# A two-layer block of attention, experts and ternary weights: the spread of linear attention over the expert loop, and where the further blocks are decided

## The chip, the cores and the metric

The kernel runs on the 8 cores of one Trainium2 chip. Cores 0 to 3 take the first of two batches, 4 to 7 the second; a core computes layer 0 for all 1024 tokens of its batch and, in layer 1, the outputs of a quarter of them. No data passes between cores. The time is that of the slowest core, in microseconds of the device. Before: 747.32 us, the median of three runs (745.37 to 749.23).

## What is computed

```python
x = L0_attn_x                                    # (2, 1024, 512)
xn = layernorm(x)
s = linear_attention(xn)       # 16 heads of 32, RoPE, elu + 1, running sums over chunks of 64, gate, projection
g = silu(shared(xn) + experts(xn))   # 32 experts of 512x256, 6 per token by grouped top-k; relu^2; two shared halves
x = x + s * g
xn = layernorm(x)
s = attention(xn)              # causal softmax, 32 heads of 16, 8 key heads
g = silu(ffn(xn))              # 512 -> 2048 -> 512, weights quantised to -1, 0, 1
x = x + s * g
```

The quantisation compares each weight with 0.7 times the mean magnitude of its whole matrix, so every element of `w1` and `w2` (4 MB each) has to be read and summed before the first can be quantised.

## The kernel before, in words

The program is a row of blocks with a barrier of all engines between them: layer norm, `route_and_shared`, `experts_and_attention`, a branch on the number of further blocks, `gate_attention`, and then layer 1. Each block holds one hand-written list of instructions per engine; engines meet only at semaphores, and each runs its list in order.

`route_and_shared` picks the experts of each token, makes the lists of tokens by expert (a block holds up to 256 tokens of one expert; an expert with more gets further blocks), computes the shared half, and splits the five projection matrices of attention into float16 high and low halves. ScalarE scales and rounds (L380, L382), GpSimd subtracts (L418).

`experts_and_attention` runs 32 experts, one iteration each. SP loads an expert's weights (1 MB) three ahead. GpSimd gathers the tokens' rows (L737), two halves of 128 an expert, and adds the results into DRAM with an indirect scatter-add (L748), which waits until the scatter-adds of the expert before have landed. TensorE turns the rows (L1053), multiplies up and down in three float16 products each (L61 to L63), and ScalarE and VectorE split, square, and scale. Woven between are the steps of linear attention: `attend(j, s)` is step s (0 to 7) of token tile j (0 to 7), `step(t)` gives the t-th of 65 such steps, two in every iteration and one behind the loop. Steps 2, 3, 4 project q, k, v; 5 projects the output of the tile before; 6 turns q; 7 and 0 add outer products to the state, 1 forms the numerator. GpSimd computes sines (L757) and a low half (L762) in them. In the same iterations SP loads a 128x512 piece of `w1` or `w2`, and ScalarE sums its magnitudes (L855), 32 pieces in all; and the input `x`, whose place held the attention's gate, is loaded again tile by tile (L714).

Then all engines read `more_count` (L2173) and branch over `further_experts`, which is not run with these inputs (L2176). `gate_attention` loads the sums (L1186), takes their sigmoid on ScalarE (L1225), and on VectorE multiplies attention by the sums (L1192) and the sigmoid (L1197), adds to `x` (L1201), and takes moments (L1205, L1207). Its VectorE list staggers three tiles, so that neighbouring instructions are independent.

## Time and profile before

| | us |
|---|---|
| median of the runs | 747.32 |
| profiled execution, its own time | 746.65 |
| its span, slowest core (6) | 744.9 |
| spans of the other cores | 731.4 to 741.7 |
| TensorE busy | 586.5 (79%) |
| VectorE, ScalarE, GpSimd busy | 445.9, 371.7, 296.3 |
| expert loop, first matmul to last down matmul | 120.15 to 496.39 |
| end of that to the start of layer 1's layer norm | 496.39 to 546.53 |

The span runs from the first to the last instruction of the core; the execution's own time is 1.75 us longer. Times in the rows are microseconds from the span's start. PE is TensorE, DVE VectorE, ACT ScalarE, POOL GpSimd; SPq and PEldq are what the sequencers of SP and TensorE did. The clock is TensorE's granted one as a share of 2.4 GHz.

### The profile page before, as it was taken

The numbers are of one execution on the slowest core, as the hardware profiler recorded it, in microseconds if no ns is written. First come the engines' busy times: TensorE is split into PE (matmuls) and PEld (weight loads), VectorE is DVE, ScalarE is ACT, GpSimd is POOL, SyncE is SP. The second block draws the span as 40 slices with busy tenths as digits, with TensorE's granted clock in tenths as the row PEclk, the third lists the DMA queues.
The fourth block names the chain that finished last, engine by engine and source line by source line (L and its number), as shares of the span: only waits on it lengthen the run. The fifth ranks groups of instructions, "written<-read, shape, count | busy, mean of one in ns | idle before, by whom it ended". The sixth has DMA issues, their size and how long they took to land. (4 is left out here: it accounts for less than half of the span.)

```text
span 744.9 us, 11885 instructions; the slowest of 8 cores (731.4 to 744.9 us)
## 1 busy us (share of the span) xinstructions
PE 586.5 (79%) x4541; PEld 366.6 (49%) x4541; DVE 445.9 (60%) x773; ACT 371.7 (50%) x531; POOL 296.3 (40%) x231
## 2 busy tenths in 40 slices
PE   0599975699899898896979989962027988969997
PEld 0467432475465655554646665630023775534453
DVE  5583992557557465464555566630778696867423
ACT  1545453673756546465555655730344373244772
POOL 0343456447448446475383875643032003200000
PEclk9789996999999999999998999995556999998998
DMA  7589303478899979899988899854356600010000
GB/s 231 153 266 281 114 1 99 137 163 195 188 247 191 227 182 202 223 197 208 225 168 230 175 254 237 172 100 56 117 171 227 230 11 5 1 58 2 4 2 29
DMA packets 44367, 111.34 MB, mean 149 GB/s; under 512 B 8464, under 2 KB 9104, under 8 KB 39952
## 3 DMA queue, kind: packets, MB, share of 16 engines
q1 hardware_dynamic: 29968, 75.90, 32.8%
q0 software_dynamic: 14336, 34.61, 26.2%
q8 instruction: 38, 0.62, 0.4%
q14 instruction: 25, 0.20, 0.1%
HBM read 88.05 MB, written 21.92 MB: 148 GB/s over the span
## 5 line engine op out<-in xcount | busy, mean ns | idle before, releaser
L748 POOL DMA_INDIRECT sum_scratch<-ex_y,m_places x64 | 111.3, 1739 | 141.5 <-issue 111.2
L737 POOL DMA_INDIRECT ex_xg<-rows_scratch,m_tokens x64 | 81.9, 1279 | 21.2 <-issue 14.5
L889 DVE COPY ex_xT<-bank 128x1024 f16<-128x1024 f16 x32 | 22.1, 692 | 110.5 <-PE bank L1053 104.0
L882 DVE SCALAR_TENSOR_TENSOR ex_wl<-m_ex_stage,ex_wh 128x2048 f16<-128x2048 f32 x32 | 73.2, 2288 | 3.8 <-ACT ex_wh L796 3.8
L61 PE MATMUL bank<-ex_xT,ex_wh 128*128 128x256 f16 x256 | 73.9, 289 | 1.7 <-ACT ex_relu L808 0.9
L62 PE MATMUL bank<-ex_xT,ex_wh 128*128 128x256 f16 x256 | 73.8, 288 | 0.0
L63 PE MATMUL bank<-ex_xT,ex_wl 128*128 128x256 f16 x256 | 73.6, 287 | 0.0
L796 ACT ACTIVATE ex_wh<-m_ex_stage 128x2048 f16<-128x2048 f32 x32 | 60.9, 1904 | 13.1 <-DMA m_ex_stage<-in_WE 8.3
L1053 PE MATMUL bank<-m_ident,ex_xg 128*128 128x128 f16 x512 | 41.0, 225 | 29.7 <-DMA ex_xg<-rows_scratch,m_tokens 24.1
L1883 DVE TENSOR_REDUCE m_mx<-bank 128x1 f32<-128x512 f32 (+2 forms) x96 | 48.3, 552 | 19.8 <-PE bank L1975 15.2
L802 ACT ACTIVATE ex_xT<-bank 128x1024 f16<-128x1024 f16 x32 | 32.6, 1019 | 54.1 <-PE bank L1053 50.9
L1053 PEld LDWEIGHTS bank<-m_ident,ex_xg 128*128 128x128 f16 x512 | 33.8, 101 | 37.8 <-DMA ex_xg<-rows_scratch,m_tokens 26.9
L1860 ACT ACTIVATE m_stage<-bank 128x1024 f32<-128x1024 f32 (+3 forms) x64 | 41.0, 650 | 22.0 <-PE bank L1995 14.6
L825 ACT ACTIVATE ex_y<-bank,ex_gate 128x512 f32<-128x512 f32 x32 | 21.9, 684 | 59.3 <-PE bank L63 55.0
L61 PE MATMUL bank<-ex_wh,ex_hh 128*128 128x512 f16 x128 | 48.7, 380 | 0.4 <-ACT ex_y L825 0.4
L62 PE MATMUL bank<-ex_wl,ex_hh 128*128 128x512 f16 x128 | 48.5, 379 | 0.0
L63 PE MATMUL bank<-ex_wh,ex_hl 128*128 128x512 f16 x128 | 48.5, 379 | 0.0
L61 PE MATMUL bank<-m_la_parts,m_xhl 128*128 128x512 f16 x96 | 37.4, 389 | 13.6 <-POOL la_v L773 13.6
L62 PE MATMUL bank<-m_la_parts,m_xhl 128*128 128x512 f16 x96 | 37.4, 390 | 0.0
L63 PE MATMUL bank<-m_la_parts,m_xhl 128*128 128x512 f16 x96 | 37.3, 389 | 0.0
L911 DVE TENSOR_SCALAR ex_y<-bank,ex_gate 128x512 f32<-128x512 f32 x32 | 23.9, 748 | 21.1 <-DMA sum_scratch<-ex_y,m_places 15.4
L2008 PE MATMUL bank<-m_stage,m_vg 128*32 128x32 f32 (+7 forms) x512 | 30.1, 308 | 4.9 <-ACT m_stage L1860 4.4
(300 smaller groups left out, 1510.3 us busy)
## 6 DMA issues: line engine op xcount, KB each, us to landing
m_ex_stage<-in_WE SPq DMA_DIRECT2D x34, 1024.0 KB
m_x<-in_x SPq DMA_DIRECT2D x16, 256.0 KB, 6.4
la_side<-in_w1T SPq DMA_DIRECT2D x16, 256.0 KB
la_side<-in_w2T SPq DMA_DIRECT2D x16, 256.0 KB
m_stage<-in_w1T SPq DMA_DIRECT2D x4, 1024.0 KB, 10.8
m_stage<-in_w2T SPq DMA_DIRECT2D x4, 1024.0 KB, 12.9
rows_scratch<-ln_xt SPq DMA_DIRECT2D x8, 256.0 KB, 2.1
sum_scratch<-rt_acc SPq DMA_DIRECT2D x1, 2048.0 KB, 7.6
```

The costliest lines, as they stand in the source:

```text
L61: pe.matmul(out, w_hi, x_hi, start=start, stop=False, **kw)
L62: pe.matmul(out, w_hi, x_lo, start=False, stop=False, **kw)
L63: return pe.matmul(out, w_lo, x_hi, start=False, stop=stop, **kw)
L737: pool.indirect_dma_start(xg[:, t % XR, :], None, m.rows_dram, bass.IndirectOffsetOnAxis(ap=m.tokens[:, t:t + 1], axis=0)).then_inc(gather ...
L748: pool.indirect_dma_start(m.sum_dram, bass.IndirectOffsetOnAxis(ap=m.places[:, at:at + 1], axis=0), y[:, i % 2, half, :], None, compute_op ...
L796: act.activation(wh[:, i % WR, :], stage[:, i % SR, :], ACT.Copy, scale=WS).then_inc(w_hi, 1)
L802: act.activation(*turned_tile(i, 0), ACT.Copy).then_inc(evacuated[0], 1)
L882: dve.scalar_tensor_tensor(wl[:, i % WR, :], stage[:, i % SR, :], WS, wh[:, i % WR, :], ALU.mult, ALU.subtract).then_inc(w_lo, 1)
L1053: mm = pe.transpose(to[:, a, c, :], x[:, at:at + P], m.ident16[:, :])
L1860: act.activation(pexp[:, u % 2, :, 0:n].rearrange("p (s h) n -> p s h n", s=2), m.bank[:, at:at + 2, 0:2 * n].rearrange("p s (h n) -> p s ...
L1883: dve.tensor_reduce(to, m.bank[:, max_bank(u), 0:n], AX.X, ALU.max).then_inc(max_done, 1)
L2008: mm = pe.matmul(m.bank[32 * r:32 * r + 32, OUT + g % 2, i * QT:QN], m.vg[:, i, g, :], pexp[:, u % 2, r, 0:QN - i * QT], start=(i == 0), s ...
```

## The change

Four things are changed together.

- The 64 slots of the loop (two an iteration) now hold 48 steps of attention instead of 64; `steps(slot)` deals them out. The other 17 (`REST`) stand behind the loop, and from the eleventh of them on one tile is gated after each step. The separate block `gate_attention` is gone: the sums are loaded into the experts' weight stage, the sigmoids go beside them in a ring of four, and a tile's gating is one chain on VectorE, tile after tile.
- The read of `more_count`, the branch and `further_experts` (with a weight stage of its own) stand ahead of `experts_and_attention`.
- The magnitudes of `w1` are summed in `route_and_shared`, in eight pieces of 128x1024 that go through the free places of the shared weights; the loop sums only `w2`, one piece in every second iteration.
- The reload of `x` follows the tiles' gates wherever they now fall; the last tiles are reloaded behind the loop.

```diff
@@ route_and_shared @@
+            def side_load(n):
+                if n >= RING:
+                    sp.wait_ge(side_used, n - RING + 1)
+                half = slice(n % 2 * DC // 2, (n % 2 + 1) * DC // 2)
+                sp.dma_start(side(n), m.ternary[n // 2][:, half]).then_inc(side_loaded[n % RING], 16)
...
+            sp.wait_ge(down_done, NS * BT)
+            for n in range(SIDES):
+                side_load(n)
             sp.wait_ge(stores, 48)
...
+            for n in range(SIDES):
+
+                act.wait_ge(side_loaded[n % RING], 16 * (n // RING + 1))
+                act.activation(side(n), side(n), ACT.Abs, accum_out=m.side_sums[:, 0, n:n + 1]
+                               ).then_inc(side_used, 1)
@@ experts_and_attention @@
-        SIDES = 2 * PIECES * DC
-        X_AFTER = 5
+        SIDES = PIECES * DC
+        STEPS, REST = 8 * NB + 1, 17
+        GATE_AT = REST - NJ + 1
...
+        def steps(slot):
+
+            return range(slot * (STEPS - REST) // (2 * n), (slot + 1) * (STEPS - REST) // (2 * n))
...
-            for j in range((n - 1 - X_AFTER) // 4 + 1, NJ):
+            late = [j for j in range(NJ) if gated_in(j) + 3 >= n]
+            for j in late[:-1]:
                 reload(j)
+            sp.wait_ge(w_hi, n)
+            sp.wait_ge(w_lo, n)
+            for half in range(BT):
+                sp.wait_ge(summed[half], 16 * n)
+            for j in range(NJ):
+                sp.dma_start(sums[:, j, :], m.sum_dram[j * P:(j + 1) * P]).then_inc(m.x_loaded[j], 16)
+            reload(late[-1])
...
-                attend(*step(2 * i))
-                attend(*step(2 * i + 1))
+                for u in steps(2 * i):
+                    attend(*step(u))
+                for u in steps(2 * i + 1):
+                    attend(*step(u))
             add_results(n - 1)
+            for u in range(STEPS - REST, STEPS):
+                attend(*step(u))
...
+            def gate_tile(j):
+
+                dve.wait_ge(m.x_loaded[j], 48)
+                dve.wait_ge(o_biased, j + 1)
+                dve.tensor_tensor(m.la_s(j), m.la_s(j), sums[:, j, :], ALU.mult).then_inc(scaled, 1)
+                dve.wait_ge(sig_done, j + 1)
+                dve.wait_ge(scaled, j + 1)
+                dve.tensor_tensor(m.la_s(j), m.la_s(j), sig[:, j % SIG, :], ALU.mult).then_inc(x_gated, 1)
+                dve.wait_ge(x_gated, j + 1)
+                dve.tensor_tensor(m.x[:, j, :], m.x[:, j, :], m.la_s(j), ALU.add).then_inc(x_added, 1)
+                if j < NJ - LATE_TILES:
+                    dve.wait_ge(x_added, j + 1)
+                    dve.bn_stats(stats[:, j, :], m.x[:, j, :]).then_inc(stats_done, 1)
+                    dve.wait_ge(stats_done, j + 1)
+                    dve.bn_aggr(m.moments[:, j, :], stats[:, j, :])
...
+            for k in range(REST):
+                attend(*step(STEPS - REST + k))
+                if k >= GATE_AT:
+                    gate_tile(k - GATE_AT)
+            gate_tile(NJ - 1)
@@ program @@
                 route_and_shared(nc, m)
-                experts_and_attention(nc, m)
 
                 count = nc.values_load(m.more_count[0:1, 0:1])
                 with nc.If(count > 0):
                     further_experts(nc, m, "fx", range(E, NB_ALL))
                 nc.end_ifs()
-            gate_attention(nc, m)
+                experts_and_attention(nc, m)
```

ScalarE at the end of `route_and_shared`, before: the last scaling and rounding of a projection, the last sigmoid, and then the loop's first instructions.

```order
L380 ACTIVATE m_la_parts<-m_la_parts 128x2048
L382 ACTIVATE m_la_parts<-m_la_parts 128x2048
L395 ACTIVATE m_x<-bank,rt_cols 128x4x128
L242 UNCONDITIONAL_BRANCH
L790 UNCONDITIONAL_BRANCH
L796 ACTIVATE ex_wh<-m_ex_stage 128x2048
```

And now: of the eight passes over `w1` (`rt_wh` and `rt_wl` are their places) the last three, the read and the branch. The next rows of its list are those of `further_experts`.

```order
L415 ACTIVATE rt_wl,m_side_sums<-rt_wl 128x1024
L415 ACTIVATE rt_wh,m_side_sums<-rt_wh 128x1024
L415 ACTIVATE rt_wl,m_side_sums<-rt_wl 128x1024
L242 UNCONDITIONAL_BRANCH
L2195 TENSOR_LOAD m_more_count
L2198 COMPARE_AND_BRANCH
L1355 UNCONDITIONAL_BRANCH
```

Eight passes, the read and the branch have moved in between the last sigmoid and the loop.

GpSimd at the end of the loop, before: gathers, the last scatter-adds (`sum_scratch`), between them the one low half (`la_aol`) of attention.

```order
L757 TENSOR_TENSOR la_t<-la_a,m_la_sin 128x16x16 x2
L762 TENSOR_TENSOR la_aol<-la_ag,la_aoh 128x512
L737 DMA ex_xg<-rows_scratch,m_tokens 128x544 x2
L748 DMA sum_scratch<-ex_y,m_places 1152x512 x8
L762 TENSOR_TENSOR la_aol<-la_ag,la_aoh 128x512
L748 DMA sum_scratch<-ex_y,m_places 1152x512 x2
L631 UNCONDITIONAL_BRANCH
```

And now, with sines (`la_t`) and low halves:

```order
L788 DMA sum_scratch<-ex_y,m_places 1152x512 x6
L797 TENSOR_TENSOR la_t<-la_a,m_la_sin 128x16x16 x2
L788 DMA sum_scratch<-ex_y,m_places 1152x512 x2
L797 TENSOR_TENSOR la_t<-la_a,m_la_sin 128x16x16 x2
L802 TENSOR_TENSOR la_aol<-la_ag,la_aoh 128x512
L788 DMA sum_scratch<-ex_y,m_places 1152x512 x2
L797 TENSOR_TENSOR la_t<-la_a,m_la_sin 128x16x16 x4
L802 TENSOR_TENSOR la_aol<-la_ag,la_aoh 128x512 x2
L648 UNCONDITIONAL_BRANCH
```

Before the last two experts' scatter-adds stand sines too, and behind the last ones those of tile 7 and two more low halves.

VectorE behind the last expert, before: low half and result of the expert, attention's last gating and bias, the sum of the magnitudes, the end of the block.

```order
L903 TENSOR_TENSOR ex_hl<-ex_relu,ex_hh 128x512
L911 TENSOR_SCALAR ex_y<-bank,ex_gate 128x512
L981 TENSOR_TENSOR la_ag<-bank,m_x 128x512
L911 TENSOR_SCALAR ex_y<-bank,ex_gate 128x512
L986 SCALAR_TENSOR_TENSOR m_la_parts<-bank,m_la_rows 128x512
L1037 TENSOR_REDUCE m_magnitude<-m_side_sums 128x2
L631 UNCONDITIONAL_BRANCH
L2173 TENSOR_LOAD m_more_count
L2176 COMPARE_AND_BRANCH
```

And now, from the first of the 17 steps' map on (`la_f`) to the second gated tile (`la_S` is the state, L1100 to L1110 the gating of a tile):

```order
L996 SCALAR_TENSOR_TENSOR la_f<-la_f,la_t 128x512
L1044 SCALAR_TENSOR_TENSOR m_la_parts<-bank,m_la_rows 128x512
L996 SCALAR_TENSOR_TENSOR la_f<-la_f,la_t 128x512
L1013 TENSOR_TENSOR la_S<-bank,m_la_mask 128x4x128
L1015 TENSOR_TENSOR la_S<-bank,m_la_mask 128x4x4
L1100 TENSOR_TENSOR m_la_parts<-m_la_parts,m_ex_stage 128x512
L1103 TENSOR_TENSOR m_la_parts<-m_la_parts,m_ex_stage 128x512
L1105 TENSOR_TENSOR m_x<-m_x,m_la_parts 128x512
L1108 BN_STATS ex_xg<-m_x 128x6
L1110 BN_AGGR m_moments<-ex_xg 128x2
L1013 TENSOR_TENSOR la_S<-bank,m_la_mask 128x4x128
L1015 TENSOR_TENSOR la_S<-bank,m_la_mask 128x4x4
```

The first tile's gating stands behind the state of tile 7, and the second behind the next step.

## Rows read from the trace of the kernel before

**Rows 1.** The page's first line: span, instructions, cores.
```profile
span 744.9 us, 11885 instructions; the slowest of 8 cores (731.4 to 744.9 us)
```

**Rows 2.** Stretches: busy us (x instructions) by engine, granted clock, DMA share, GB/s.
```profile
147.00:496.00 349.00, 313.76 (x2211) 204.33 (x2212) 203.91 (x325) 199.73 (x288) 202.10 (x149) 0.96 0.87 200
496.00:547.00 51.00, 5.78 (x15) 1.85 (x14) 21.16 (x40) 8.31 (x14) 8.46 (x9) 0.58 0.39 78
```

**Rows 3.** Waits of 150 to 490, TensorE: waiter, releaser, total us, times, longest.
```profile
PE bank L1053 <- DMA ex_xg<-rows_scratch,m_tokens: 24.1, 11, 3.7
```

**Rows 4.** GpSimd in order of time: start, us, what [idle before]; last row: all scatter-adds.
```profile
264.76 1.63 POOL L748 DMA_INDIRECT sum_scratch<-ex_y,m_places  x1 [7.33 <-issue]
...
503.15 1.56 POOL L748 DMA_INDIRECT sum_scratch<-ex_y,m_places  x1 [0.31 <-issue]
504.16 1.74 POOL L762 TENSOR_TENSOR la_aol<-la_ag,la_aoh 128x512 f16<-128x512 f32 x1
...
510.95 1.56 POOL L748 DMA_INDIRECT sum_scratch<-ex_y,m_places  x1 [0.30 <-issue]
...
L748 POOL DMA_INDIRECT sum_scratch<-ex_y,m_places x64: 1562/1620/3712, 151.3 to 510.9; - x64
```

**Rows 5.** The tail: GpSimd's drain by line, then SP and VectorE in order of time.
```profile
L631 POOLq DRAIN  x1: 3500/3500/3500, 516.6 to 516.6; - x1
...
521.02 7.09 SPq L1186 DMA_DIRECT2D ga_sums<-sum_scratch  x8
...
525.41 1.34 DVE L1192 TENSOR_TENSOR m_la_parts<-m_la_parts,ga_sums 128x512 f32<-128x512 f32 x2 [13.45 <-DMA ga_sums<-sum_scratch]
...
530.88 0.69 DVE L1205 BATCH_NORM_STATS2 ga_stats<-m_x 128x6 f32<-128x512 f32 x1
531.60 0.18 DVE L1207 BATCH_NORM_AGGREGATE m_moments<-ga_stats 128x2 f32<-128x6 f32 x1
...
546.53 0.69 DVE L138 BATCH_NORM_STATS2 ln_stats<-m_x 128x6 f32<-128x512 f32 x1 [1.76 <-PEq L2180]
```

**Rows 6.** Ahead of the loop by engine; then TensorE's read and branch by line.
```profile
115.45 0.67 ACT L395 ACTIVATE m_x<-bank,rt_cols 128x512 f32<-128x512 f32 x1
...
115.62 4.06 POOL L418 TENSOR_TENSOR m_la_parts<-m_la_parts 128x2048 f16<-128x2048 f32 x1 [4.02 <-ACT m_la_parts L382]
...
120.15 0.61 PE L61 MATMUL bank<-m_la_parts,m_xhl 128*128 128x512 f16 x1 [13.62 <-POOL la_v L773]
...
L2173 PEldq TENSOR_LOAD <-m_more_count x1: 488/488/488, 520.4 to 520.4; - x1
...
L2176 PEldq COMPARE_BRANCH  x1: 3780/3780/3780, 521.0 to 521.0; - x1
```

**Rows 7.** Group of Abs in the loop; DMA queue and issues of 150 to 490.
```profile
L855 ACT ACTIVATE la_side<-la_side 128x512 f32<-128x512 f32 x32 | 19.9, 621 | 0.0
...
q1 hardware_dynamic: 9282, 38.93, 37.8%
...
la_side<-in_w1T SPq DMA_DIRECT2D x14, 256.0 KB
```

**Rows 8.** TensorE in order of time, around the end of the last expert.
```profile
495.80 0.38 PE L62 MATMUL bank<-ex_wl,ex_hh 128*128 128x512 f16 x1
496.01 0.38 PE L63 MATMUL bank<-ex_wh,ex_hl 128*128 128x512 f16 x1
...
505.95 0.61 PE L61 MATMUL bank<-m_la_parts,la_aoh 128*128 128x512 f16 x1 [9.56 <-POOL la_aol L762]
506.35 0.63 PE L62 MATMUL bank<-m_la_parts,la_aoh 128*128 128x512 f16 x1
```

**Rows 9.** TensorE's groups of 120 to 497: x count, busy us, mean ns, idle before.
```profile
L62 PE MATMUL bank<-m_la_parts,m_xhl 128*128 128x512 f16 x96 | 37.4, 390 | 0.0
...
L1093 PE MATMUL bank<-la_v,la_f 64*128 64x129 f32 x128 | 18.5, 284 | 1.6 <-DVE la_S L957 1.5
L1110 PE MATMUL bank<-la_S,la_qT 128*64 128x132 f32 x128 | 13.0, 282 | 0.0
```

More of the change, by code:

```diff
@@ L300, in route_and_shared @@
         g_mm, g_sig = sem("g_mm"), sem("g_sig")
+        side_loaded, side_used = [sem(f"side_loaded{i}") for i in range(RING)], sem("side_used")
         w_hi, w_lo = sem("w_hi"), sem("w_lo")
@@ L692, in step, with gated_in @@
             return divmod(t + 5, 8)
+        def steps(slot):
+            return range(slot * (STEPS - REST) // (2 * n), (slot + 1) * (STEPS - REST) // (2 * n))
+        def gated_in(j):
+            return next((s // 2 for s in range(2 * n) if 8 * j + 5 in steps(s)), n)
         block = ctx.enter_context(nc.Block())
@@ L851, in side_sum @@
             def side_sum(s):
-                w, k = divmod(s, SIDES // 2)
                 act.wait_ge(side_loaded[s % 2], 16 * (s // 2 + 1))
-                act.activation(side[:, s % 2], side[:, s % 2], ACT.Abs, accum_out=m.side_sums[:, w, k:k + 1]
+                act.activation(side[:, s % 2], side[:, s % 2], ACT.Abs, accum_out=m.side_sums[:, 1, s:s + 1]
                                ).then_inc(side_used, 1)
@@ L870, in _ @@
                     relu_of(i + 1)
-                attend(*step(2 * i))
+                for u in steps(2 * i):
+                    attend(*step(u))
                 if i + 1 < n:
@@ L874, in _, with sigmoid @@
                 results(i)
-                attend(*step(2 * i + 1))
-                side_sum(i)
+                for u in steps(2 * i + 1):
+                    attend(*step(u))
+                if i % 2:
+                    side_sum(i // 2)
+            def sigmoid(j):
+                act.wait_ge(m.x_loaded[j], 48)
+                if j >= SIG:
+                    act.wait_ge(x_gated, j - SIG + 1)
+                act.activation(sig[:, j % SIG, :], sums[:, j, :], ACT.Sigmoid).then_inc(sig_done, 1)
+            for k in range(REST):
+                attend(*step(STEPS - REST + k))
+                if k >= GATE_AT:
+                    sigmoid(k - GATE_AT)
+            sigmoid(NJ - 1)
         @block.vector
@@ L1029, in _ @@
                     split(i + 2)
-                attend(*step(2 * i))
+                for u in steps(2 * i):
+                    attend(*step(u))
                 if i + 1 < n:
@@ L1033, in _ @@
                 results(i)
-                attend(*step(2 * i + 1))
-            attend(*step(2 * n))
-            dve.wait_ge(side_used, SIDES)
-            dve.tensor_reduce(m.magnitude[:, :], m.side_sums[:, :, :], AX.X, ALU.add)
+                for u in steps(2 * i + 1):
+                    attend(*step(u))
+            def gate_tile(j):
[12 more added lines that the diff above has]
+                    dve.bn_aggr(m.moments[:, j, :], stats[:, j, :])
+            dve.wait_ge(side_used, SIDES)
+            dve.tensor_reduce(m.magnitude[:, 0:1], m.side_sums[:, 0, 0:2 * PIECES], AX.X, ALU.add)
+            dve.tensor_reduce(m.magnitude[:, 1:2], m.side_sums[:, 1, 0:SIDES], AX.X, ALU.add)
+            for k in range(REST):
+                attend(*step(STEPS - REST + k))
+                if k >= GATE_AT:
+                    gate_tile(k - GATE_AT)
+            gate_tile(NJ - 1)
         @block.tensor
@@ L1163, in _ @@
                     turn(i + 2, 1)
[L1164 removed]
+                for u in steps(2 * i):
+                    attend(*step(u))
                 down(i)
[L1166 to L1229 removed]
@@ L1232, in further_experts @@
+                for u in steps(2 * i + 1):
+                    attend(*step(u))
+            for u in range(STEPS - REST, STEPS):
+                attend(*step(u))
 def further_experts(nc, m, tag, blocks):
```

78 lines of the change are left out of this document (16 added, 62 removed).

## The prediction

> **What bounds the kernel now.** I read the page's span first [rows 1], then the busy time by stretch, the waits of the expert loop, the order of time at its two seams, and last the groups of TensorE. By stretch, the loop (147 to 496) has TensorE busy 313.8 of 349 us with the DMA engines at 0.87; the tail (496 to 547) has TensorE busy 5.8 of 51 us at a mean granted clock of 0.58 [rows 2]. A second hole lies ahead of the loop, 13.6 us of TensorE [rows 6]. The reader is to see two resources near their limit in the loop, and none in the tail.
>
> In the loop TensorE is held up mostly by gathers: 24.1 us in all, 11 times [rows 3]. GpSimd issues gather and scatter-add in one queue, and a scatter-add waits until the one before has landed: the one at 264.76 found the engine idle for 7.33 us. Behind the last expert, with little other traffic, scatter-adds of one half are 7.8 us apart (503.15, 510.95) [rows 4]. First scatter to last, the loop runs at (510.9 - 1.9 - 151.3) / 31 = 11.5 us an expert (the last is a second half, 1.9 behind the first).
>
> The tail is serial: last down matmul at 496.4 [rows 8], last scatter issued until 512.5, GpSimd's drain from 516.6 to 520.1, `more_count` read, sums loaded from 521.02, gating on VectorE from 525.41, layer norm from 546.53 [rows 4, 5]. So it lasts 50.1 us, of which gating takes 19.4.
>
> **Part A: w1 magnitudes and the decision, before the loop.** ScalarE's last sigmoid there ends at 116.12, GpSimd's last low half at 119.68, and this one opens the loop [rows 6]. Now ScalarE has eight Abs over 128x1024 behind its sigmoids. Over 128x512 one takes 0.62 [rows 7]; twice that, 1.24 us, is taken for 128x1024 with its read of the accumulator. Back to back that ends at 116.1 + 8 x 1.24 = 126.0. But the ring holds four: the eighth load is issued when the fourth Abs is done, at 121.1. A 256 KB load of the sums lands 4.4 us after its issue [rows 5], and 512 KB I take as 5.4 (4.4 if size costs nothing, 6.5 if it queues behind the three loads ahead). Then 121.1 + 5.4 + 1.24 = 127.7: +8.0, ends +6.4 and +9.4.
>
> The decision (read and branch) sat in the tail, where the sums' load, issued by SP at once, hid the other engines' part. Reading costs 0.49, and TensorE's branch over the experts' code that is not run took 3.78 us [rows 6], while SP, which had little code to pass, issued its load 0.1 us behind the read [rows 5]. Now nothing runs beside it: TensorE's first projection waits for all of it. 0.49 + 3.78 + 0.3 of barrier = +4.6; ends +0.5 and +5.6. The Trainium skill ("Runtime: NRT & Kernel Launch", Instruction fetch mechanics) says that a taken branch to code outside the small window fetched ahead must first fetch its page; the 3.78 us agree with it, and by the page it moves along with the branch, where whoever counts SP's row alone gets some 4 us less. **A = +12.6** (+6.9 to +15).
>
> **Part B: the tail.** Sixteen of the 64 steps that the slots held now follow the last expert (the seventeenth was there before): two tiles of attention less the three projections of a tile 8 that doesn't exist. They are in program order ahead of the gating: the first gated tile stands behind step 10 of 17 on VectorE. I follow the chain in the clock of before:
> - Output projection of tile 5 waits for its low half on GpSimd, behind the scatter-adds of expert 30. In before this half runs at 504.16 and takes 1.74, and the projection starts at 505.95 [rows 4, 8]. Now k's sines go ahead of it, taken at 1.6, a little under that half: 507.6.
> - TensorE is then just out of a wait: its matmuls last 0.61 to 0.63 from 505.95 on and 0.38, 0.21 apart, at 495.80 [rows 8]: 1.2 GHz in place of 2.4, or 0.43 from start to start for 512 columns. Twelve: 5.2 us, to 512.8.
> - Bias and map on VectorE, 0.69 each for 512 columns [rows 5]: 514.2. Two outer products at 18.5 / 16 = 1.16, two state copies at about 0.9, the numerator at 13.0 / 8 = 1.6 [rows 9]: 519.9. Division about two VectorE passes, 1.3, and four transposes about half a pair of outer products, 0.65: 521.9.
> - q, k and v of tile 7: the first at 1.2 GHz (5.2), two at 2.4 (2.6 each). The group's mean of 390 ns at 0.38 for a fast and 0.63 for a slow one [rows 8, 9] says that some 4 in 96 of each kind were slow, a dozen in all: those behind the one long wait. k is there at 529.7; bias, sines, both rotations with v's bias between, relu and exp (2 x 0.62), the output projection of tile 6 (2.6), bias, map: 537.7; outer product and state: 539.8.
> - From there VectorE is the bound. Sums and sigmoids are long there. A gated tile is now one chain, each instruction waiting for the one before: 3 x 0.72 + 0.72 + 0.1 = 3.0 (the 0.72 is BATCH_NORM_STATS to its successor [rows 5]), 2.2 for the two without moments: 22.4; plus 3.4 of attention's own state, division, gating and bias. The last projection (5.2, slow) lies under tiles 4 and 5. So 565.6, and 1.8 to the layer norm as before: 567.4 in place of 546.5.
>
> **B = +20.9**, though the drain (3.5) and the decision are gone: they are not late any more, attention is. From below +13, if bubbles that I counted overlap; from above +32 (rival 2).
>
> **Part C: the loop.** TensorE loses, a tile, 48 matmuls at 0.215 (10.3, the spacing of rows 8), 2 x 1.16, 1.6 and two sets of transposes at about 0.65: 15.6; two tiles less 36 matmuls (7.7): 23.5 us. If all other waits stay, that is the gain; 25.5 if a tenth of the gathers' waits goes with it. But TensorE is only one of two near limits. Half the magnitudes' loads leave too: 14 x 256 KB in 150 to 490; on a queue that takes 37.8% of these 340 us for 38.93 MB [rows 7] that is 3.7 MB x 3.3 us = 12 us of DMA work, which is the gain if DMA is the limit. If only the landing of scatter-adds is, it is small, -4 or so. I take **C = -18**, 0.58 us an expert: 10.9 us, near the middle of 12 and 23.5.
>
> **Sum.** +12.6 + 20.9 - 18 = +15.5. Profiled execution: span 744.9 to 760.4, its run 746.65 to 762.2; the median of the runs shown is 0.7 above that run: **763 us**.
>
> **Rivals.** (1) *The loop does not follow.* The gathers' wait takes the place of TensorE's work, C = -4. For it: the 7.33 us at 264.76. Against: pairs of light and heavy experts alternate, so TensorE does bound some. 763 + 14 = 777.
> (2) *Every burst of the tail is slow.* The projections of tile 7 and 6 come after waits of some us; if k, v and the output projection too go at 1.2 GHz, +7.8, and small matmuls +3: 774. For it: the slow ones from 505.95 on and clock 0.58 over the tail. Against: one dozen slow of 288. The Trainium skill's rule in "TensorE: Matmul & The Clock Gate", HAM oscillation, is this rival: short bursts between long waits each start at the low clock.
> (3) *The tail is hidden.* If the chain to step 10 takes no longer than the scatter-adds, gating starts when the sums land, 516.6 + 4.4 = 521.0, and ends with 25.8 + 1.8 at 548.6: B = +2, 744. It would need 19 us less than I count.
> (4) *Faster.* In the loop the lighter traffic shortens the landing of scatter-adds, and the expert's pace falls to 10.2, between 11.5 and the 7.8 of the quiet end: C = -41, 740. It decides from 10.4 an expert, where C eats A + B = 33.5. For it: 7.8 is far below 11.5. Against: TensorE alone would need (313.8 - 23.5) / 31 = 9.4, and had gaps besides.
> (5) *The move costs no entry.* If Abs and branch lie beside other work, A = +1: 751. GpSimd's 119.68 leaves only 3.6 us to ScalarE, so no.
>
> **From this the numbers.** Forecast 0.50 (its own range 756 to 771), rival 1 0.18, 2 0.12, 3 0.05, 4 0.09, 5 0.06. Range 747 to 777. What a measurement tells from no change is about 0.5%, 3.7 us: faster 0.10, same 0.08, slower 0.82.
>
> **What would show it.** Loop opened at about 132 (first projection) and not 120; TensorE idle over 20 us ahead of it; 10.9 us between scatter blocks; last down matmul near 491; then about 43 us to the first gated tile and 26 to the last, and the sums landed well before the first. I am wrong if the loop's pace is under 10.4, or if the first gated tile waits for the sums and not for the order on VectorE.

## The result, and the profile after

The changed kernel took 769.28 us (median of 4 runs, 768.91 to 772.4) where the kernel before, in the same session, took 748.28 (745.37 to 755.83). The ratio is 1.0263, with a 95% interval of 1.0168 to 1.0358: slower, though the interval leaves open whether by as much as 2%; the time is above the forecast of 763, inside its range. Executions in which one die was disturbed (its cores longer, at a lower clock) are left out of every ratio and mean difference here, and where too few others were left no ratio is given.

The profiled execution took 769.61. Its slowest core was core 7 (before, core 6). The page's first line, then two stretches of that core with the columns of [rows 2]:

```profile
span 767.6 us, 11863 instructions; the slowest of 8 cores (751.9 to 767.6 us)
...
149.00:506.00 357.00, 307.99 (x2148) 200.61 (x2146) 190.96 (x300) 194.17 (x256) 195.68 (x146) 0.93 0.81 187
506.00:570.00 64.00, 34.62 (x163) 19.59 (x160) 43.88 (x77) 14.30 (x25) 14.83 (x15) 0.78 0.25 58
```

Against [rows 2], both limits of the loop are less used (TensorE 307.99 of 357 us, DMA 0.81 and not 0.87), and its granted clock fell from 0.96 to 0.93. A loop in which TensorE, VectorE, ScalarE and the DMA engines have all become freer and that is hardly shorter points to a chain of waits; the experiments have to show which. The tail has grown from 51 to 64 us.

One core is a poor ruler here, since the slowest is another one in nearly every execution. So I read the same three seams in the order of time of each core, and take the mean of the eight: the first projection (entry), the last down product, the first instruction of the second layer norm.

| mean of 8 cores, us | entry | loop | tail | rest | span |
|---|---|---|---|---|---|
| before | 118.8 | 372.0 | 50.6 | 196.4 | 737.8 |
| after | 133.5 | 361.9 | 66.4 | 197.9 | 759.6 |
| measured difference | +14.7 | -10.1 | +15.8 | +1.5 | +21.8 |
| predicted | A +12.6 | C -18 | B +20.9 | 0 | +15.5 |

The entry, in order of time on core 7: ScalarE (first and last Abs and its idle times), SyncE, GpSimd, TensorE, and then TensorE's branch by its line. They answer to [rows 6]:

```profile
116.13 1.05 ACT L415 ACTIVATE rt_wh<-rt_wh 128x1024 f32<-128x1024 f32 x1
...
122.17 1.06 ACT L415 ACTIVATE rt_wh<-rt_wh 128x1024 f32<-128x1024 f32 x1 [1.79 <-DMA rt_wh<-in_w1T]
...
125.94 1.06 ACT L415 ACTIVATE rt_wl<-rt_wl 128x1024 f32<-128x1024 f32 x1 [2.61 <-DMA rt_wl<-in_w1T]
...
128.47 1.06 ACT L415 ACTIVATE rt_wl<-rt_wl 128x1024 f32<-128x1024 f32 x1
129.43 0.19 ACT L415 ACTIVATION_READ_ACCUMULATOR rt_wl<-rt_wl 128x1 f32 x1
133.43 1.91 ACT L840 ACTIVATE ex_wh<-m_ex_stage 128x2048 f16<-128x2048 f32 x1 [3.81 <-issue]
...
120.41 0.37 SPq L343 DMA_DIRECT2D rt_wl<-in_w1T  x1
...
115.73 4.07 POOL L435 TENSOR_TENSOR m_la_parts<-m_la_parts 128x2048 f16<-128x2048 f32 x1 [4.02 <-ACT m_la_parts L394]
...
135.25 0.61 PE L61 MATMUL bank<-m_la_parts,m_xhl 128*128 128x512 f16 x1 [28.62 <-issue]
...
L2198 PEldq COMPARE_BRANCH  x1: 4681/4681/4681, 130.5 to 130.5; - x1
```

GpSimd is done at 119.80, as before; ScalarE is done at 129.6. It waited 1.79 us for the fifth load and 2.61 us for the sixth, and the last two sums then follow with hardly a gap, the eighth from 128.47, though its load was issued at 120.41. Then comes the branch, and TensorE has been idle for 28.6 us.

The waits of the loop (150 to 495, core 7; waiter, releaser, total, times, longest) answer to [rows 3]:

```profile
PE bank L1135 <- DMA ex_xg<-rows_scratch,m_tokens: 34.7, 14, 4.9
PE bank L1175 <- DVE la_S L1015: 5.3, 2, 2.8
...
POOL sum_scratch L788 <- issue: 107.3, 52, 8.7
...
DVE ex_y L969 <- DMA sum_scratch<-ex_y,m_places: 19.7, 7, 5.6
ACT ex_y L869 <- DMA sum_scratch<-ex_y,m_places: 18.4, 5, 5.0
```

TensorE's wait for gathered rows went up from 24.1 to 34.7 us in nearly the same stretch: nearly 11 us of what the thinner attention freed on it came back as a longer wait. In the mean of the eight cores (140 to 475) it rose from 20.4 to 32.0 us. The tail, in order of time on core 7 (TensorE, GpSimd, SyncE, VectorE), answers to [rows 5, 8]:

```profile
511.18 0.61 PE L61 MATMUL bank<-m_la_parts,la_aoh 128*128 128x512 f16 x1 [2.98 <-POOL la_aol L802]
...
525.50 0.38 PE L61 MATMUL bank<-m_la_parts,m_xhl 128*128 128x512 f16 x1
...
509.38 1.74 POOL L802 TENSOR_TENSOR la_aol<-la_ag,la_aoh 128x512 f16<-128x512 f32 x1
...
514.71 1.58 POOL L788 DMA_INDIRECT sum_scratch<-ex_y,m_places  x1 [0.27 <-issue]
...
526.92 4.00 SPq L766 DMA_DIRECT2D m_ex_stage<-sum_scratch  x8
...
541.01 0.17 DVE L1015 TENSOR_TENSOR la_S<-bank,m_la_mask 128x16 f32<-128x16 f32 x1
541.09 0.69 DVE L1100 TENSOR_TENSOR m_la_parts<-m_la_parts,m_ex_stage 128x512 f32<-128x512 f32 x1
...
567.38 0.69 DVE L1105 TENSOR_TENSOR m_x<-m_x,m_la_parts 128x512 f32<-128x512 f32 x1
569.86 0.69 DVE L138 BATCH_NORM_STATS2 ln_stats<-m_x 128x6 f32<-128x512 f32 x1 [1.79 <-PEq L2202]
```

The first gated tile (541.09) has no idle time ahead of it but VectorE's own attention work: the sums, asked for from 526.92 to 530.3, took at most 6.1 us each to land, so they were there by 536.4. So the order on VectorE bounds the tail, not the scatter-adds.

The row at 525.50 is the first projection of tile 7, at 0.38 us a matmul. That is so on core 7 alone: on the seven others the first 4 to 7 of these twelve matmuls took about 0.63, as here on core 0, and the next 24 (k and v) were fast on every core.

```profile
509.37 0.63 PE L61 MATMUL bank<-m_la_parts,m_xhl 128*128 128x512 f16 x1
```

### The profile page after: what moved, and what is told of

Same layout as the page of the kernel before. It is cut to its first block and busy times, and to the rows that moved or that the text cites. A ratio compares the mean times of both kernels' runs of the same rounds, so it can differ in the third digit from the quotient of the medians.

```text
span 767.6 us, 11863 instructions; the slowest of 8 cores (751.9 to 767.6 us)
## 1 busy us (share of the span) xinstructions
PE 598.9 (78%) x4541; PEld 372.4 (49%) x4541; DVE 448.7 (58%) x774; ACT 372.0 (48%) x514; POOL 291.4 (38%) x230
## 5 line engine op out<-in xcount | busy, mean ns | idle before, releaser
L777 POOL DMA_INDIRECT ex_xg<-rows_scratch,m_tokens x64 | 76.8, 1200 | 20.3 <-issue 14.0
L61 PE MATMUL bank<-ex_xT,ex_wh 128*128 128x256 f16 x256 | 77.5, 303 | 2.1 <-issue 1.0
L62 PE MATMUL bank<-ex_xT,ex_wh 128*128 128x256 f16 x256 | 77.2, 302 | 0.0
L63 PE MATMUL bank<-ex_xT,ex_wl 128*128 128x256 f16 x256 | 76.7, 299 | 0.0
L1135 PE MATMUL bank<-m_ident,ex_xg 128*128 128x128 f16 x512 | 41.6, 227 | 41.7 <-DMA ex_xg<-rows_scratch,m_tokens 34.7
L840 ACT ACTIVATE ex_wh<-m_ex_stage 128x2048 f16<-128x2048 f32 x32 | 61.0, 1905 | 19.5 <-DMA m_ex_stage<-in_WE 15.5
L61 PE MATMUL bank<-m_la_parts,m_xhl 128*128 128x512 f16 x96 | 37.1, 387 | 28.6 <-issue 28.6
L62 PE MATMUL bank<-ex_wl,ex_hh 128*128 128x512 f16 x128 | 50.2, 392 | 0.0
L63 PE MATMUL bank<-ex_wh,ex_hl 128*128 128x512 f16 x128 | 50.2, 392 | 0.0
L797 POOL TENSOR_TENSOR la_t<-la_a,m_la_sin 128x256 f32<-128x256 f32 x32 | 27.4, 1001 | 22.2 <-DVE la_a L977 22.2
## 6 DMA issues: line engine op xcount, KB each, us to landing
m_stage<-in_w2T SPq DMA_DIRECT2D x4, 1024.0 KB, 15.8
```

Source lines behind the costliest of these rows:

```text
L61: pe.matmul(out, w_hi, x_hi, start=start, stop=False, **kw)
L62: pe.matmul(out, w_hi, x_lo, start=False, stop=False, **kw)
L63: return pe.matmul(out, w_lo, x_hi, start=False, stop=stop, **kw)
L777: pool.indirect_dma_start(xg[:, t % XR, :], None, m.rows_dram, bass.IndirectOffsetOnAxis(ap=m.tokens[:, t:t + 1], axis=0)).then_inc(gather ...
L797: ins = pool.tensor_tensor(out[:, :, r, :], heads[:, :, 1 - r, :], sn, ALU.mult)
L840: act.activation(wh[:, i % WR, :], stage[:, i % SR, :], ACT.Copy, scale=WS).then_inc(w_hi, 1)
```

## The experiments

All differences are to the kernel before, measured in the same minutes. The loop column is the mean of 8 cores of one profiled execution, so a difference of 2 or 3 us in it can be chance; the two columns behind it are means over the executions that were compared, of the eight cores and of the slowest one, as differences to before.

| run | what | loop | cores' mean | slowest | ratio (95%) |
|---|---|---|---|---|---|
| e1 | w1 alone | 372.2 | +9.7 | +16.7 | 1.0234 (1.0182 to 1.0286) |
| e2 | decision alone | 369.4 | +1.8 | +3.2 | 1.0048 (1.0009 to 1.0087) |
| e3 | after, full rate | 367.0 | +13.6 | +18.1 | 1.0307 (1.0251 to 1.0364) |
| e6 | after again | 359.6 | +20.8 | +24.6 | 1.0326 (1.0248 to 1.0403) |
| e4 | after, half rate | 359.1 | +69.6 | +72.9 | 1.0984 (1.0922 to 1.1046) |
| e8 | after, filled | 368.3 | +27.0 | +31.3 | 1.0408 (1.0338 to 1.0478) |
| e5 | after, two sums | 347.2 | +7.4 | +13.7 | none |
| e7 | best of | 368.8 | -0.2 | -0.3 | 0.9997 (0.9956 to 1.0038) |
| e9 | e7 with two sums | 371.2 | -2.1 | +4.5 | 1.0063 (1.0013 to 1.0113) |
| e10 | e9 at 3/4 | 360.5 | +12.7 | +16.4 | 1.0225 (1.0172 to 1.0279) |
| e11 | e9, early weights | 363.5 | -4.9 | -2.6 | none |
| e12 | e7, early weights | 369.9 | +1.6 | +3.6 | 1.0054 (1.0017 to 1.0091) |

### The parts ahead of the loop: e1 and e2

e1 takes only the first part of the change over:

```diff
+            for n in range(SIDES):      # routing: eight sums of w1
...
+                act.activation(side(n), side(n), ACT.Abs, accum_out=m.side_sums[:, 0, n:n + 1]
...
-                side_sum(i)                # the loop: sums of w2 alone
+                if i % 2:
+                    side_sum(i // 2)
```

> The kernel before, with the magnitudes of w1 alone moved into routing, and the loop over the experts summing w2 in every second expert; attention's rate, the decision and the gating as before. Theory A (the price at the entry stands by itself): the last sum of w1 ends some 8 us after the end of GpSimd's last split, so the loop opens 8 to 10 us later (mean of the cores 127 to 129 us instead of 118.8); the loop is as long as before within 2 us, since these loads and sums lie beside other work; total +7 to +9 us, about 756. Theory B (the sums of w1 burdened the loop's DMA queues): the entry is as in A, but the loop is 4 to 8 us shorter, so that some of the 10 us that the loop gained in the changed kernel comes from here; total +0 to +4 us, about 750.

Measured: entry 128.7, loop 372.2, cores' mean +9.7. That is theory A: at the full rate, halving the loop's magnitude loads gave the loop nothing. The total missed both theories, since the slowest core is +16.7: the loops of single cores ran from 363 us (core 1) to 383 (core 4).

e2 moves only the decision (and gives the block that is not run a weight stage of its own):

```diff
-                experts_and_attention(nc, m)
                 count = nc.values_load(m.more_count[0:1, 0:1])
                 ...
                 nc.end_ifs()
+                experts_and_attention(nc, m)
```

> The kernel before, with the decision on the further blocks alone moved ahead of the experts; rate, w1 and the gating block as before. Theory A: the read of the count and the branch stand exposed ahead of the loop, +4 to +5 us, and behind the loop only about 1 us comes back, since the way from GpSimd's drain (3.5 us from 516.6) to the loads of the sums (521.0) stays; total +3 to +4 us, about 751.5. Theory B: behind the loop as much comes back as the entry costs, total within 1 us of before, about 748.

Measured: entry 123.6 (+4.8), tail 47.6 where the profile of before has 50.6, cores' mean +1.8, slowest core +3.2. Entry and total are theory A's. The tail cannot decide between them: e1, which still has the decision behind the loop, shows 47.6 too, so these 3 us need not be the decision's, and the 50.6 of before may be on the high side. The entries add up: +9.9 and +4.8 are the +14.7 of the changed kernel.

### The rate: e3, e6 and e4

```diff
-        STEPS, REST = 8 * NB + 1, 17
+        STEPS, REST = 8 * NB + 1, 1      # e3; in e4: 33
...
```

(in e3 the eight tiles are then gated one after the other behind the last step)

> The changed kernel with the rate of attention put back: 64 of the 65 steps run in the loop, one behind it, then the eight tiles are gated one after the other in the experts' block; entry as in the changed kernel. Theory A (the rate made the 10 us that the loop gained, and the late tiles the 16 us of the tail): the entry stays at 133.5 us in the mean, the loop is back at 370 to 374 us, the tail from the last down product to the second layer norm falls to 45 to 50 us (51 before; the drain and the barrier between experts and gating are gone); total +8 to +13 us over before, about 758. Theory B (the loop gained by the other parts of the change, not by the rate): the loop stays at 362 us, total about 0 to +3 us, about 749.

> The changed kernel itself, to have it on the chip and in the minutes of the other runs of this call. Theory A (the parts add up): entry 133 to 134 us, loop 361 to 363 us, tail 66 us in the mean of the cores, total +19 to +25 us over the kernel before. Theory B (the 10 us by which its loop was shorter than before was one run's luck with the granted clock): the loop comes out at 366 us or more.

> The changed kernel at half the rate: 32 steps of attention in the loop and 33 behind it, gating beside the last. Theory A (the loop is paced by the chain of scatter-adds and gathers as soon as TensorE has less to do): a second quarter taken off TensorE brings the loop less than the first did, 3 to 6 us (loop 356 to 359 us), and 16 more steps behind the loop cost 2.2 us each (35.5 us for the 16 steps up to the first gated tile in the changed kernel), so the tail is some 100 us; total +28 to +34 us over the changed kernel, about 800. Theory B (TensorE's work paces the loop at every rate): the second quarter brings 10 us or more again, total +20 to +25 us over the changed kernel, about 791.

Measured: the loop is 367.0 us at the full rate, 359.6 at three quarters (361.9 in the first profile), 359.1 at half. The first quarter brings 5 to 7 us, the second 0.5 to 3: theory A of e4, and more sharply than it said. e3's 367.0 lies between its two theories (370 to 374, and 362): of the 10 us that the loop had gained, the rate made 5 to 7 by these profiles and the rest of the change, or chance, the others. But e3's profiled execution was its quickest (mean of its cores 742.5, of the compared ones 748.5), so its loop is too short here and the share of the rate too small. An estimate from the mean differences (+13.6, +20.8 and +69.6), less those of the other seams in the profiles, gives the first quarter some 13 us and the second 0.6: the rate alone can account for the whole gain, and the second quarter is worth next to nothing either way. The tail is 45.6 in e3, 66.4 and 66.8 at three quarters, 115.6 at half: 16 late steps cost 21 us, the next 16 cost 49, where e4's expectation had 35.5 and so a total of 28 to 34 us over the changed kernel; it came to 49. Why late steps get dearer was not taken apart. Repeated, the changed kernel gave an entry of 132.9 us and a ratio of 1.0326 where it first had 1.0263.

What became of TensorE's time is in its stretch from 140 to 490 (columns of [rows 2]) and in its waits from 140 to 475. First the kernel e4, core 0:

```profile
140.00:490.00 350.00, 272.89 (x1949) 182.27 (x1948) 172.67 (x263) 187.45 (x240) 185.72 (x134) 0.90 0.78 191
...
PE bank L1135 <- DMA ex_xg<-rows_scratch,m_tokens: 68.4, 21, 7.9
POOL sum_scratch L788 <- issue: 122.5, 52, 8.2
```

and the changed kernel again (e6), core 7:

```profile
140.00:490.00 350.00, 299.38 (x2131) 196.24 (x2130) 192.27 (x301) 193.14 (x252) 201.05 (x148) 0.94 0.81 194
...
PE bank L1135 <- DMA ex_xg<-rows_scratch,m_tokens: 33.8, 16, 5.5
```

From three quarters to half TensorE is 26 us less busy and waits 35 us longer for gathered rows (in the mean of the eight cores 31.5 and 64.0). The granted clock goes along: 0.974 before, 0.95 after, 0.91 at half (means of the cores). Lighter work makes longer gaps, and behind them the same matmuls take longer.

### Is TensorE's own work worth anything? e8

```diff
+                    for _ in range(6):
+                        pe.matmul(m.bank[:, TURN, 0:250], m.ident16[:, :], m.xh[:, 0, 0:250], ...)
                     pe.wait_ge(gathered[t % XR], 16 * (t // XR + 1))
```

> The changed kernel with six matmuls of 250 columns added for each expert, ahead of TensorE's wait for the gathered rows; their result is overwritten. At full clock they take 0.62 us an expert, 20 us over the loop, about what the thinned attention took off TensorE (the estimate was 0.58 us an expert), and none of the work that it took off the other engines. Theory A (TensorE has that time to spare, since it waits for gathered rows 34.7 us in all; the rows' arrival is the pace): the waits for rows fall by about as much as the filler takes and the loop stays within 3 us of the changed kernel's. Theory B (TensorE's own work still sets the pace wherever it does not wait, so that what it was relieved of is what the loop gained): the loop grows by 10 to 20 us, back to 372 us or more.

Measured: the loop is 368.3 us, 6.4 to 8.7 longer than the changed kernel's two profiles, between the theories. TensorE's waits for rows fell only to 29.3 us on core 7 (33.8 in e6; in the mean of the cores from 31.5 to 24.3), while the filler took this much there (group by line: count, busy, mean ns):

```profile
L1132 PE MATMUL bank<-m_xhl,m_ident 128*128 128x250 f16 x192 | 26.1, 273 | 0.8 <-DVE ex_xT L947 0.8
```

So some 20 to 26 us of TensorE's time move the loop by some 7.5: between three and four tenths. About 7 us were taken out of the waits for rows and about 7.5 were added to the loop. The reading that experts which wait for rows take the filler for nothing and the others pay for it fits this but was not checked expert by expert, nor was it shown that attention taken out is exchanged at the same rate.

### Is it the chain of scatter-adds? e5

```diff
-                        pool.wait_ge(summed[half], 16 * i)
+                    if i >= 2:
+                        pool.wait_ge(summed[i % 2][half], 16 * (i // 2))
-                    pool.indirect_dma_start(m.sum_dram, ...
+                    pool.indirect_dma_start((m.sum_dram, m.sum_odd)[i % 2], ...
```

> The changed kernel with two buffers of sums in DRAM: experts of even number scatter-add into the one, those of odd number into the other, so that a scatter-add waits for the one two experts back (with one buffer, for the one just before). The second buffer is neither cleared nor added to the result; its share of the sums is left out. Theory A (the chain of scatter-adds through GpSimd's queue is what holds the loop's pace once TensorE has less to do, the queue standing 107.6 us before scatter-adds and the gathers behind them coming late, 34.7 us on TensorE): the waits of TensorE for gathered rows fall below 10 us and the loop gets 5 to 10 us shorter than the changed kernel's, 352 to 357 us in the mean of the cores. Theory B (the chain has slack, and the gathers are late for the load on the DMA queues): the wait before scatter-adds moves to the landing of other transfers, and the loop stays within 3 us of the changed kernel's.

This kernel's second buffer is left out of the result, so its total is not that of a whole kernel; its loop can be compared. Measured: the loop is 347.2 us against 359.6 in e6, 12 less, more than theory A said. On core 1 (140 to 475):

```profile
ACT ex_wh L842 <- DMA m_ex_stage<-in_WE: 29.9, 8, 7.5
PE bank L1137 <- DMA ex_xg<-rows_scratch,m_tokens: 11.8, 9, 3.2
POOL sum_scratch L789 <- issue: 6.5, 24, 0.3
POOL sum_odd_scratch L789 <- issue: 6.3, 22, 0.5
```

GpSimd's standing before scatter-adds has nearly gone (107.3 us in the changed kernel on core 7, 12.8 here), and with it most of TensorE's waits for gathers: in the mean of the cores 31.5 us in e6 and 8.6 here. Only the buffer of a scatter-add and what it waits for were changed, so at this rate the gathers were late because they stood in GpSimd's queue behind a scatter-add that waited for the one before it. What is late next is in the first row: the experts' weights, 29.9 us on ScalarE, where core 1 of e6 has 7.5.

### Towards a kernel that beats both: e7, e9, e10, e11, e12

e7 keeps what cost nothing: full rate, gating in the experts' block, decision first, all magnitudes in the loop. It also takes the last thing ahead of the loop [rows 6] from GpSimd:

```diff
-            for s in range(LA_WEIGHTS):          # GpSimd
+            for s in range(LA_WEIGHTS - 1):
...
+            dve.tensor_tensor(m.la_half(last, 1), m.la_parts[:, last + 1], m.la_half(last, 0), ALU.subtract)
```

> Meant to beat both: the full rate with the gating in the experts' block (no drain and barrier between them), the decision ahead of the experts, all magnitudes in the loop as before, and the last split of the attention weights (4.06 us on GpSimd, the last thing ahead of the loop in the kernel before) given to VectorE. Theory A (the seams add up): the entry is that of the decision alone, 123.6 us, less about 2 us, so 121 to 122 us; the loop 367 to 372 us; the tail 45 to 46 us, as in the changed kernel at full rate; total -4 to +1 us against before, about 741 where before has 743. Theory B (the slowest core decides, and its loop is lengthened by stretches of low clock whatever the seams do): the mean of the cores falls by 2 to 4 us, the slowest core does not follow, total +1 to +6 us.

Measured: entry 121.6, loop 368.8, tail 47.8, all at or near theory A (the tail 2 us above it); ratio 0.9997. No difference to before can be told.

e9 adds the second buffer of sums, now complete:

```diff
+            for j in range(NJ + 1):              # SyncE, in routing
+                sp.dma_start(m.sum_odd[j * P:(j + 1) * P], zeros[:, :]).then_inc(stores, 16)
...
+                pool.tensor_tensor(sums[:, j, :], sums[:, j, :], odd(j), ALU.add).then_inc(joined, 1)
```

> Meant to beat both, and complete: the kernel e7 (full rate, gating in the experts' block, decision first, magnitudes in the loop, last split on VectorE) with two buffers of sums. The second is cleared in routing and added back in the tail: eight more loads of 256 KB, and one addition a tile on GpSimd (about 1 us each, beside VectorE's gating). Theory A (the chain of scatter-adds paces the loop at the full rate too): with TensorE's waits for rows (18.5 and 19.2 us on two cores of e7) gone, and its clock at full more of the time, the loop falls from 368.8 to 352 to 358 us; the tail grows by 2 to 4 us from 47.8; total 7 to 14 us below before, ratio 0.981 to 0.991. Theory B (at the full rate TensorE's own work is the pace, and the chain only took over when that was thinned): the loop stays at 365 us or more, total -1 to +4 us against before.

Measured: ratio 1.0063, loop 371.2. Theory A (a loop of 352 to 358) missed clearly. The loop is theory B's, 365 or more, and the total (slowest core +4.5) lies just outside it. TensorE's waits for gathered rows did go, from 19.2 us in e7 to 2.1 in the mean of the cores, but ScalarE's waits for weights grew from 5.2 to 25.1: at the full rate, relaxing the chain of scatter-adds alone gave the loop nothing. The cores fell into groups: loops of 363 to 370 us on cores 1, 2, 3, 5 and 7, and of 381 to 384 on 0, 4 and 6. Here is the wait table of core 0 and then the place in order of time, VectorE and TensorE:

```profile
ACT ex_wh L839 <- DMA m_ex_stage<-in_WE: 33.7, 11, 5.3
...
PE bank L1196 <- DVE la_ao L1028: 12.3, 6, 4.1
...
SPq L732 <- ACT la_side L898: 314.5, 28, 23.8
...
262.11 2.29 DVE L938 SCALAR_TENSOR_TENSOR ex_wl<-m_ex_stage,ex_wh 128x2048 f16<-128x2048 f32 x1 [4.03 <-ACT ex_wh L839]
...
261.10 0.38 PE L63 MATMUL bank<-ex_wh,ex_hl 128*128 128x512 f16 x1
265.62 1.11 PE L1196 MATMUL bank<-m_ident,la_ao 128*128 128x128 f32 x4 [4.14 <-DVE la_ao L1028]
266.52 0.63 PE L61 MATMUL bank<-m_la_parts,m_xhl 128*128 128x512 f16 x1
266.95 0.63 PE L62 MATMUL bank<-m_la_parts,m_xhl 128*128 128x512 f16 x1
```

A reading of this chain: the weights are late, so ScalarE's half of them is late, so VectorE stands 4.03 us before its own half, with attention's division queued behind it; TensorE stands 4.14 us; and the matmuls that took 0.38 before that gap take 0.63 behind it. On core 1 the first two rows read 15.1 and 2.4. Over the eight cores ScalarE's wait for weights goes with the loop: 12.5 to 18.2 us where the loop is 363, 25.1 and 27.3 where it is 367 and 370, 32.0 to 36.6 where it is 381 to 384. Why the weights are late, the SyncE row does not show by itself: SyncE stands before the loads of side tiles for 314.7 us on core 1 too, and for 308.7 on core 0 of before, where ScalarE waits for weights 5.2 us. That the weights' loads come behind such a wait in SyncE's order is a suspicion that e11 tests.

e10 prices the rate with two sums:

> The kernel of the run before this one (two sums, decision first, magnitudes in the loop, last split on VectorE) at three quarters of the rate, with 17 steps behind the loop and the gating beside them, as in the changed kernel. It prices the rate where the chain of scatter-adds doesn't pace the loop. Theory A (the prediction's step, 0.58 us an expert or 18 us a loop, holds as soon as the chain is out of the way): the loop is 13 to 18 us shorter than the one at the full rate, some 340 to 345 us. Theory B (what TensorE is relieved of comes back only in part for another reason, the granted clock or the loads of the experts' weights): the loop is less than 10 us shorter. In both the tail is 17 to 20 us longer than at the full rate, so the total is no better than at the full rate in A and 8 to 14 us worse in B.

Measured: loop 360.5, 10.7 us below e9's 371.2, which lies between the theories and is muddied by e9's slow cores; tail 70.7, 26 more than e9's 44.9 where 17 to 20 were expected, so the total is 15 us worse than e9's. e5 at the same rate had 347.2. The main difference in the loop is that e10 sums all magnitudes there. Its gathers are late again (19.5 us in the mean of the cores, 8.6 in e5), and its weights more so (43.5 us of ScalarE, 26.2 in e5). On core 0, TensorE's wait for them and the issues of weights (count, KB, median us to landing; 10.6 on core 1 of e5):

```profile
PE bank L1137 <- DMA ex_xg<-rows_scratch,m_tokens: 29.0, 11, 6.8
...
m_ex_stage<-in_WE SPq DMA_DIRECT2D x28, 1024.0 KB, 12.1
```

So taking w1 out of the loop was worth nothing at the full rate under one buffer (e1), and seems to be worth something at three quarters with two. The two kernels differ in more than this (the last split on VectorE, the clearing and adding of the second buffer), and whether SyncE's queue or the bytes do it was not taken apart.

e11 and e12 issue the weights' loads one expert earlier, ahead of the side tile's load:

```diff
...
+            load(SR)
             for s in range(2):
                 side_load(s)
             for i in range(n):
-                if i + SR < n:
-                    load(i + SR)
+                if i + SR + 1 < n:
+                    load(i + SR + 1)
```

> The kernel e9 (two sums, full rate) with the loads of the experts' weights issued one expert earlier: in SyncE's program the load of an expert's weights now stands ahead of the load of a side tile, whose wait for ScalarE's sum holds the queue (314.5 us of 335 in the profile of e9, core 0). In e9 the cores fell into two groups, with loops of some 363 and some 381 us; in the slow group ScalarE waited 33.7 us for weights (15.1 us on core 1 of the other group), VectorE stood behind it, and TensorE had gaps ahead of the turned attention output (12.3 against 2.4 us) with matmuls at the low clock after them. Theory A (late weights make the slow group): the waits for weights fall below 5 us on every core, the loops draw together at 360 to 366 us, the slowest core comes to 730 to 735 us, ratio to before 0.985 to 0.990. Theory B (the order of VectorE's and ScalarE's work makes it, the weights being late only as a consequence or beside it): the waits for weights vanish, two groups stay, ratio 1.000 to 1.008.

> The kernel e7 (one buffer of sums, full rate, gating in the experts' block, decision first, last split on VectorE) with the same earlier loads of the experts' weights. Theory A (weights were late there as well, 14.8 us of ScalarE's time on core 6, and VectorE behind them): the loop gets 2 to 4 us shorter than e7's 368.8 us, ratio to before 0.993 to 0.998. Theory B (with one buffer the chain of scatter-adds paces the loop, and weights that land earlier collide with the gathers on the DMA queues): the loop is as long as in e7 or up to 3 us longer, ratio 0.999 to 1.005.

Measured, e11: no wait of ScalarE for weights is left on any of the eight cores, the loops lie from 359 to 369 us (mean 363.5) and the two groups are gone: theory A for the mechanism, and the place of the weights' loads in SyncE's order is shown to be what made them late. The mean of its cores is 4.9 us below before, but only two of its executions could be compared, 735.33 and 743.37 us against a median of 742.77 for before, so that it beats both kernels is not shown. e12: ratio 1.0054, loop 369.9, theory B; ScalarE's waits for weights are gone here too, and the loop is no shorter. At the full rate neither step alone shortens e7's loop of 368.8 us (two sums 371.2, early weights 369.9) and both together bring it to 363.5. So two chains lie side by side there, and removing one uncovers the other; neither can be called the pace by itself.

## Why the prediction was right in sign, and which steps missed

The total came out 6.4 us above the forecast in the cores' mean: +2.1 at the entry, -5.1 in the tail, +7.9 in the loop, +1.5 in the rest. That it lies as near as this is partly luck: the miss of the tail hides more than half of that of the loop.

**Part A, +12.6; measured +14.7.** The mechanism held and both terms were shown apart, the decision +4.8 (4.6 counted) in e2, w1 +9.9 (8.0 counted) in e1. TensorE's branch took 4.68 us on core 7, against the 3.78 used; on three other cores of each kernel it took 3.4 to 4.8, wherever it stood, so the price did move along with the branch. That is in keeping with the Trainium skill's statement on fetching a far page ("Runtime: NRT & Kernel Launch", Instruction fetch mechanics). The mis-sized term is the landing of the loads. I took 5.4 us, at most 6.5; the sixth load took 7.6 to land, its Abs starting at 125.94, and the Abs of the eighth starts 8.1 us after its issue at 120.41. Rival 5 (the move costs no entry) is out.

**Part B, +20.9; measured +15.8.** Right in kind: the sums landed before they were wanted, VectorE's order bounded the tail, and gating took 27.0 us (541.09 to 568.1) for 25.8 counted. The step that failed is the chain to the first gated tile, 43.4 us counted and 35.5 measured on core 7 (505.6 to 541.09), 37.7 in the mean of the cores. Most of it is one term. I had tile 5's low half behind the scatter-adds of expert 30, and its projection 11.2 us after the last down product. The order held, but the time did not: the second of these two scatter-adds was issued 6.8 us after the last down product in before, and 1.4 us after it here, so the low half ran at 509.38 and the projection began after 5.6 (6.0 in the mean). The other term is the first projection of tile 7, counted at the low clock with 5.2 us; it took 3.9 in the mean, since only its first matmuls were slow, and 2.8 on core 7. Rival 2 had k, v and the output projection of tile 6 slow as well; they ran at 0.38 a matmul on all eight cores, so it is out. Of what the Trainium skill describes ("TensorE: Matmul & The Clock Gate", HAM oscillation) the trace shows a burst that starts slow behind a wait, on seven cores of eight, but the bursts next to it did not. One premise was wrong at no cost: the sigmoids were not there long before, the first began on ScalarE at 540.21, 0.9 us ahead of the first gated tile. The same 16 steps cost 20.8 us against e3, whose gating has no drain ahead of it. Rival 3 (hidden tail) is out.

**Part C, -18; measured -10.1.** This is the step that missed by most, by its size and by its grounds. I priced TensorE's relief at 0.58 us an expert, as a middle between TensorE and DMA as the two limits. At the rate of the changed kernel the runs showed a third thing in their place, the order of the scatter-adds with the gathers behind them: a second quarter taken off TensorE gave at most 3 us (e4), 20 to 26 us put back cost some 7.5 (e8), and 12 us came at once when the wait of one scatter-add for the one before was relaxed (e5). Rival 1 had this mechanism (the gathers' wait takes TensorE's place) at C = -4; the truth lies between it and the forecast. DMA bandwidth as a limit, the other half of my middle, found no support under one buffer and at the full rate: e1 took the w1 loads out and gained nothing. The kernel with w1 in the loop at three quarters of the rate and one buffer was not run, so what w1 did at that rate stays open. Rival 4 (10.2 us an expert) was not seen: first scatter to last, core 7 ran at (514.7 - 1.9 - 163.8) / 31 = 11.3.

**What stays open.** In e1 the slowest core lost 16.7 us and the mean 9.7; late weights explain such a spread in e9, but in e1's slowest core they cost ScalarE 2.2 us in all. The rest's +1.5 us was not seen again in e6 (196.4).

## What to carry to other kernels

When work is taken off the busiest engine, ask first what the others were in time for only because that engine was slow; a thinner loop is worth measuring at two thinnings, since the second shows whether the first had already met another limit. Where two chains lie side by side, as scatter-adds and weights did at the full rate, mending one alone shows nothing. A chain that leads through one in-order queue, here scatter-adds with the next gathers behind them and weights behind side tiles, can be the pace while every utilisation is below nine tenths. Where the slowest of eight cores is the metric, compare the mean of the cores too: it tells a change of the work from a change of the spread.

## What the runs showed of the hardware that I had not expected

- A branch past the same code took 4681 ns on TensorE's weight queue by its own record, while on ScalarE it was recorded with 45 ns and the 3.81 us showed as idle time before its next instruction. Whether the idle time is the same price in another row, nothing here shows.
- GpSimd's drain at the end of the experts' block took 4.99 us though its last scatter-add had been issued 39 us earlier (3.50 us before); in the changed kernel it began at 553.8 and lay beside the gating.
- A relieved TensorE was granted a lower clock: 0.974, 0.95, 0.91 in the mean of the loop at full, three-quarter and half rate, so that part of the relief is paid in slower matmuls.
